# Vectors read into 16 partitions and doubled on the chip, and a list of steps of its own for each of five stretches

## The diff under test

The vectors are read into partitions 0 to 15 (`FAN`), all three behind one another, and a step VX copies them within the chip from 16 to 32, to 64 and to 128 partitions. VX is done in the stretches of groups 0 and 2 alone. In layer 0 the first vector's load moves from the start to VL, with the others. The shared list H_STEPS and the three M_STEPS lists become three whole lists, and all five lists have another order.

```diff
+FAN = 16
...
             def load_vector(layer, i):
                 v = (b_lin, ln_a, ln_b)[i]
-                sp.dma_start(vec[:, i, :], v[layer:layer + 1, :].to_broadcast([P, H])).then_inc(vec_loaded, 16)
+                sp.dma_start(vec[0:FAN, i, :], v[layer:layer + 1, :].to_broadcast([FAN, H])).then_inc(vec_loaded, 16)
+
+            def spread_vectors(layer, j):
+                sp.wait_ge(vec_spread[j - 1] if j > 1 else vec_loaded, (16 if j > 1 else 48) * (layer + 1))
+                n = FAN << (j - 1)
+                sp.dma_start(vec[n:2 * n, :, :], vec[0:n, :, :]).then_inc(vec_spread[j], 16)
...
-            load_vector(0, 0)
             load_adjacency(0, 0)
...
                         sp.wait_ge(w_split, SPLITS_W)
-                        for i in range(1, 3):
+                        for i in range(3):
                             load_vector(0, i)
+                    if kind == "VX" and first in (0, PER):
+
+                        spread_vectors(layer, step[1])
...
                         if t == 0:
-                            dve.wait_ge(vec_loaded, 48 * (layer + 1))
+                            dve.wait_ge(vec_spread[3], 16 * (layer + 1))
```

Of the lists, the lines that the text speaks of (before: H_STEPS stood at the head of the stretches of groups 0 to 2):

```diff
-H_STEPS = """
-    UC.0 HP.0.2 HK.0.5 TX.0.1 TX.1.1 HP.0.5 UC.1 S.5 U.0 HP.0.1 HP.0.3 T.0 HP.1.2 HK.0.1 HK.0.6 HP.0.6 EX HH.0.11
-    U.1 HA.0.d+b HP.1.4 HA.0.c+b EM HA.0.t+b HK.1.4 HL.0.11 TX.3.1 HP.0.7 adj HH.0.12 HL.0.12 EP HL.0.22 HH.0.22
-    TX.2.1 SA.0 ET TL.0 HK.1.5 HP.1.5 HP.0.4 T.3 TL.3 TL.1 HK.1.1 HA.1.d+b T.1 HP.1.1 TL.2 T.2 HL.0.21 SL.0 HH.0.21
...
+PLAIN_STEPS = """
+    TX.0.1 UC.0 U.0 U.1 SA.0 SA.1 HA.0.d+b HK.0.5 HA.0.c+b EM CP.0 TL.0 SL.0 HA.0.t+b TX.1.1 HP.0.2 S.5 T.0 VX.1 TX.3.1
+    VS.6 UC.1 HL.0.11 HK.0.1 HL.0.12 HL.0.22 EX HK.0.6 HH.0.11 HH.0.12 VS.7 EP HH.0.22 ET TL.3 TL.1 VX.2 VS.8 HA.1.d+b
...
+    HH.0.21 HH.1.11 V.3 HH.1.12 VS.3 HH.1.22 HP.1.7 HH.1.21 M.0.0.4 CE.0 M.1.0.4 adj C.1 CE.1 VD.5 VS.4 VS.5 VX.3 V.4
...
+NEXT_STEPS = """
...
+    HL.0.12 ET HH.0.22 VD.15 RES.0 HL.0.22 T.0 TL.0 HK.1.4 HK.1.5 TX.1.1 VS.4 VS.6 HK.1.1 adj HP.1.4 SA.1 VD.16 FA.3
+    HA.1.d+b HP.0.7 HP.1.5 HP.0.4 HP.1.1 TL.3 TL.1 TL.2 VX.2 VX.3 C.0 T.3 T.1 V.12 VS.8 HK.1.6 HL.0.21 HL.1.11 VD.4
...
 LAST_STEPS = """
...
-    HK.1.1 HL.0.21 CP.0 CP.1 HP.1.1 HA.1.d+b C.0 HH.1.11 CE.0 HK.1.6 C.1 HP.1.6 CE.1 RES.2 HL.1.11 F.0 HA.1.c+b
-    HP.1.3 HH.1.12 HP.1.7 FN.0 F.1 HL.1.12 HH.1.22 HH.1.21 CP.2 FN.1 HA.1.t+b FA.0 CP.3 FA.1 HA.1.e+b HL.1.22 RES.3
...
+    HL.0.21 RES.2 HK.1.1 HH.1.11 HA.1.d+b HP.1.5 HP.0.4 HP.1.1 CE.0 RES.3 C.0 C.1 CE.1 HP.1.6 HP.1.3 HP.1.7 HL.1.11 F.0
+    FN.0 F.1 HA.1.c+b HA.1.t+b HA.1.e+b HL.1.12 HL.1.22 HL.1.21 HK.1.6 HH.1.12 HH.1.22 HH.1.21 FN.1 CE.2 CE.3 C.2 C.3
```

More of the change, by code:

```diff
@@ L99 @@
-    R.2 V.10 VD.12 VS.10 X.3.2 S.2 R.3 VS.11 V.11 M.8.0.4 SL.0 N.2.2 WT.2 WB.2 VD.13 N.3.2 WBL.2 M.9.0.4 V.12 SY.1
-    SX.1 RL.0 RL.1 VS.12 V.13 RL.2 S.3 WA.2 VD.14 M.10.0.4 SA.1 WC.2 RL.3 VS.13 V.14 VD.15 WCL.2 M.11.0.4 VD.16
-    VS.14 SL.1 S.4 VL
-"""
-H_STEPS = """
-    UC.0 HP.0.2 HK.0.5 TX.0.1 TX.1.1 HP.0.5 UC.1 S.5 U.0 HP.0.1 HP.0.3 T.0 HP.1.2 HK.0.1 HK.0.6 HP.0.6 EX HH.0.11
-    U.1 HA.0.d+b HP.1.4 HA.0.c+b EM HA.0.t+b HK.1.4 HL.0.11 TX.3.1 HP.0.7 adj HH.0.12 HL.0.12 EP HL.0.22 HH.0.22
-    TX.2.1 SA.0 ET TL.0 HK.1.5 HP.1.5 HP.0.4 T.3 TL.3 TL.1 HK.1.1 HA.1.d+b T.1 HP.1.1 TL.2 T.2 HL.0.21 SL.0 HH.0.21
-    C.0 HL.1.11 HA.1.c+b HK.1.6 HH.1.11 SA.1 HA.1.t+b HH.1.12 SY.0 HH.1.22 HA.1.e+b HP.1.6 HP.1.3 HL.1.12 HL.1.22
-    HP.1.7 SX.0 HL.1.21 HH.1.21
@@ L111 @@
-"""
[L114 to L118, removed]
-"""
[L121 to L133, removed]
+    X.0.1 V.0 N.0.1 VS.0 VD.2 X.1.1 N.1.1 V.1 X.2.1 VS.1 VS.2 P.0 P.1 M.0.0.2 V.2 VD.3 N.2.1 WL.0 X.3.1 M.1.0.2 VD.4
@@ new lines @@
+    N.3.1 X.0.2 X.1.2 P.2 P.3 M.0.2.4 VS.3 V.3 VS.4 M.1.2.4 WL.1 V.4 VD.5 WT.0 VS.6 WBL.0 WA.0 WB.0 SA.0 VD.6 M.2.0.4
+    WL.2 VS.5 V.5 WC.0 S.0 VD.7 WCL.0 M.3.0.4 V.6 R.0 VD.8 R.1 V.7 VS.8 VS.9 VD.9 VS.10 SL.0 VS.7 WT.1 M.4.0.4 WB.1
+    WBL.1 V.8 M.5.0.4 N.0.2 N.1.2 A WA.1 XL.2.2 SY.0 VD.10 V.9 S.1 M.6.0.4 WC.1 WCL.1 R.2 R.3 XL.3.2 VD.11 M.7.0.4 S.2
+    RL.0 V.10 SA.1 M.8.0.4 WT.2 VD.12 X.2.2 X.3.2 SX.0 V.11 WB.2 M.9.0.4 N.2.2 VS.11 VD.13 WBL.2 V.12 N.3.2 RL.1 VS.12
+    VS.13 VD.14 WA.2 WC.2 WCL.2 SL.1 V.13 S.3 M.10.0.4 M.11.0.4 V.14 SY.1 VD.15 RL.3 RL.2 SX.1 VS.14 VL VD.16 S.4
@@ new lines @@
+"""
+PLAIN_STEPS = """
+    TX.0.1 UC.0 U.0 U.1 SA.0 SA.1 HA.0.d+b HK.0.5 HA.0.c+b EM CP.0 TL.0 SL.0 HA.0.t+b TX.1.1 HP.0.2 S.5 T.0 VX.1 TX.3.1
+    VS.6 UC.1 HL.0.11 HK.0.1 HL.0.12 HL.0.22 EX HK.0.6 HH.0.11 HH.0.12 VS.7 EP HH.0.22 ET TL.3 TL.1 VX.2 VS.8 HA.1.d+b
+    TX.2.1 HP.0.5 TL.2 T.3 T.1 HP.0.1 HP.0.3 HP.1.2 HP.0.6 HA.1.c+b HA.1.t+b HK.1.4 HK.1.5 HP.1.4 HP.0.7 HP.1.5 HP.0.4
+    HP.1.1 HL.0.21 C.0 HK.1.1 HP.1.6 HK.1.6 T.2 HL.1.11 HL.1.12 HA.1.e+b SY.0 SX.0 CP.1 CP.2 HL.1.22 HL.1.21 HP.1.3
+    HH.0.21 HH.1.11 V.3 HH.1.12 VS.3 HH.1.22 HP.1.7 HH.1.21 M.0.0.4 CE.0 M.1.0.4 adj C.1 CE.1 VD.5 VS.4 VS.5 VX.3 V.4
+    V.5 M.2.0.4 C.2 VD.6 M.3.0.4 F.0 RL.0 VD.7 SY.1 V.6 VD.8 V.7 FA.0 S.0 M.4.0.4 M.5.0.4 VD.9 CE.2 CP.3 F.1 F.2 V.8
+    V.9 VD.10 VS.9 VS.11 S.1 FA.1 M.6.0.4 VD.11 M.7.0.4 SX.1 S.2 VS.10 CE.3 V.10 VD.12 RL.1 VS.12 SL.1 C.3 FA.2 M.8.0.4
+    V.11 VD.13 F.3 V.12 M.9.0.4 VS.13 VD.14 FA.3 S.3 V.13 VD.15 M.10.0.4 M.11.0.4 V.14 RL.3 VD.16 RL.2 VS.14 A S.4
@@ new lines @@
+"""
+CHANGE_STEPS = """
+    SA.0 VX.3 UC.0 U.0 HK.0.5 HP.0.2 TX.1.1 U.1 UC.1 S.5 HK.0.1 HA.0.d+b HP.0.5 TX.3.1 EX SL.0 EM SA.1 SL.1 TX.0.1 adj
+    CP.0 HP.0.1 HP.0.3 HP.1.2 HK.0.6 HP.0.6 HA.0.c+b HA.0.t+b HP.1.4 HP.0.7 EP HP.1.5 HP.0.4 HH.0.11 HL.0.11 HH.0.12
+    HH.0.22 HL.0.12 T.0 T.3 HL.0.22 TL.0 TL.3 ET TL.1 T.1 HA.1.d+b HK.1.4 HK.1.5 HK.1.1 TX.2.1 TL.2 HL.0.21 HP.1.1
+    HA.1.c+b T.2 CP.1 C.0 HK.1.6 HL.1.11 HH.0.21 HH.1.11 SY.0 SX.0 V.3 HA.1.t+b HP.1.6 HH.1.12 HA.1.e+b HH.1.22 HH.1.21
+    VS.3 SY.1 WL.0 WA.0 HL.1.12 HP.1.3 HP.1.7 HL.1.22 VS.6 M.0.0.4 V.4 HL.1.21 CE.0 VS.4 VS.7 M.1.0.4 WA.1 VS.8 VS.9
+    VX.2 CP.2 VS.10 CE.1 M.2.0.4 WT.0 SX.1 VS.5 C.1 VD.5 V.5 WB.0 WBL.0 M.3.0.4 S.0 WL.1 F.0 F.1 VD.6 VD.7 WC.0 FA.0
+    WCL.0 V.6 V.7 M.4.0.4 M.5.0.4 C.2 FA.1 S.1 S.2 VX.1 VD.8 WB.1 RL.0 V.8 WL.2 RL.1 VD.9 WT.1 WBL.1 CE.2 M.6.0.4 C.3
+    WCL.1 WC.1 VD.10 V.9 VD.11 CE.3 CP.3 V.10 M.7.0.4 F.2 F.3 VS.11 VS.12 M.8.0.4 WT.2 RL.3 V.11 VD.12 V.12 RL.2 FA.2
+    FA.3 WA.2 WB.2 WBL.2 VD.13 VD.14 S.3 M.9.0.4 M.10.0.4 WCL.2 WC.2 M.11.0.4 S.4 VS.13 V.13 VS.14 V.14 A VD.15
@@ new lines @@
+"""
+NEXT_STEPS = """
+    UC.0 VS.14 SA.0 U.0 U.1 HP.0.2 UC.1 HA.0.d+b S.5 HK.0.5 VS.13 HK.0.1 EX VX.1 EM HH.0.11 SL.0 HA.0.c+b TX.0.1
+    HL.0.11 EP HP.0.5 HP.0.1 TX.3.1 VD.12 HK.0.6 HH.0.12 V.14 HA.0.t+b FA.0 HP.0.3 VD.13 TX.2.1 CP.0 HP.1.2 HP.0.6
+    HL.0.12 ET HH.0.22 VD.15 RES.0 HL.0.22 T.0 TL.0 HK.1.4 HK.1.5 TX.1.1 VS.4 VS.6 HK.1.1 adj HP.1.4 SA.1 VD.16 FA.3
+    HA.1.d+b HP.0.7 HP.1.5 HP.0.4 HP.1.1 TL.3 TL.1 TL.2 VX.2 VX.3 C.0 T.3 T.1 V.12 VS.8 HK.1.6 HL.0.21 HL.1.11 VD.4
+    HA.1.c+b HL.1.12 HA.1.t+b HA.1.e+b T.2 HH.0.21 HH.1.11 HH.1.12 HP.1.6 HP.1.3 HP.1.7 SY.0 VS.3 HH.1.22 HH.1.21 CP.1
+    CP.2 SX.0 HL.1.22 M.0.0.4 HL.1.21 CE.0 V.3 M.1.0.4 C.1 CE.1 VS.9 FA.2 V.4 VD.5 VS.12 VD.6 F.0 CP.3 M.2.0.4 M.3.0.4
+    VS.5 S.0 C.2 V.5 VD.7 V.6 VD.8 M.4.0.4 M.5.0.4 VD.14 VS.7 RES.1 CE.2 S.1 V.7 V.8 F.1 VD.9 VD.10 M.6.0.4 M.7.0.4 V.9
+    C.3 CE.3 VD.11 S.2 S.3 M.8.0.4 V.10 V.11 A M.9.0.4 V.13 F.2 F.3 M.10.0.4 M.11.0.4 VS.10 VS.11 SY.1 SX.1 SL.1 S.4
+    FA.1
@@ L134 @@
 """
 LAST_STEPS = """
-    HK.0.5 UC.0 HP.0.2 U.0 HP.0.5 S.5 HP.0.1 HP.0.3 HA.0.d+b UC.1 HK.0.1 U.1 HP.1.2 HH.0.11 HK.0.6 HL.0.11 HA.0.c+b
-    EX EM EP HP.0.6 HA.0.t+b HH.0.12 HL.0.12 HP.1.4 HL.0.22 HK.1.4 HH.0.22 ET HP.0.7 HK.1.5 HH.0.21 HP.1.5 HP.0.4
-    HK.1.1 HL.0.21 CP.0 CP.1 HP.1.1 HA.1.d+b C.0 HH.1.11 CE.0 HK.1.6 C.1 HP.1.6 CE.1 RES.2 HL.1.11 F.0 HA.1.c+b
-    HP.1.3 HH.1.12 HP.1.7 FN.0 F.1 HL.1.12 HH.1.22 HH.1.21 CP.2 FN.1 HA.1.t+b FA.0 CP.3 FA.1 HA.1.e+b HL.1.22 RES.3
-    HL.1.21 C.2 CE.2 CE.3 F.2 FR.0 FR.1 FA.2 F.3 C.3 FA.3
+    FA.3 HP.0.2 U.0 U.1 S.5 HA.0.d+b HP.0.5 UC.0 UC.1 HK.0.5 HK.0.1 HK.0.6 HK.1.4 HA.0.c+b EM HP.0.1 HL.0.11 EX HH.0.11
@@ L143 @@
+    HP.0.3 HP.1.2 EP HP.0.6 HP.1.4 HP.0.7 FA.0 HH.0.12 CP.0 HH.0.22 HK.1.5 HA.0.t+b CP.1 HL.0.12 HL.0.22 HH.0.21 ET
+    HL.0.21 RES.2 HK.1.1 HH.1.11 HA.1.d+b HP.1.5 HP.0.4 HP.1.1 CE.0 RES.3 C.0 C.1 CE.1 HP.1.6 HP.1.3 HP.1.7 HL.1.11 F.0
+    FN.0 F.1 HA.1.c+b HA.1.t+b HA.1.e+b HL.1.12 HL.1.22 HL.1.21 HK.1.6 HH.1.12 HH.1.22 HH.1.21 FN.1 CE.2 CE.3 C.2 C.3
+    FA.2 CP.2 CP.3 F.2 FR.0 FA.1 FR.1 F.3
 """
@@ L153, in regions @@
     assert groups == 4
-    h_steps = steps_of(H_STEPS)
-    return [(-1, steps_of(FIRST_STEPS)), (0, h_steps + steps_of(M_STEPS_PLAIN)),
-            (1, h_steps + steps_of(M_STEPS_CHANGE)), (2, h_steps + steps_of(M_STEPS_NEXT)), (3, steps_of(LAST_STEPS))]
+    return [(-1, steps_of(FIRST_STEPS)), (0, steps_of(PLAIN_STEPS)), (1, steps_of(CHANGE_STEPS)),
+            (2, steps_of(NEXT_STEPS)), (3, steps_of(LAST_STEPS))]
```

(1 more changed line is left out.)

## What the kernel has to compute

```python
h = jnp.maximum(_layernorm(x, axis=-1), 0.0)           # x: 128 graphs, 64 nodes, 768 wide
for l in range(2):
    m_left = jnp.einsum('bsh,oh->bso', h, W_left[l])
    m_right = jnp.einsum('bsh,oh->bso', h, W_right[l])
    u_left = jnp.einsum('bih,bjh->bij', h, m_left) / temper
    u_right = jnp.einsum('bih,bjh->bij', h, m_right) / temper
    u = u_left * adj_tri + u_left * diag_mask + u_right * jnp.swapaxes(adj_tri, 1, 2)
    delta_exp_u = jnp.exp(u) * adj
    attention = delta_exp_u / (jnp.sum(delta_exp_u, axis=2, keepdims=True) + 1e-10)
    h_lin = jnp.einsum('bsh,oh->bso', h, W_lin[l]) + b_lin[l]
    ctx = jnp.matmul(attention, h_lin)
    h = relu(_layer_norm(ctx, ln_a[l], ln_b[l]))
return x + h
```

## The kernel as it stood

| | |
|---|---|
| time, median of 3 runs | 422.4 us (421.49 to 422.4) |
| span of the profiled execution, its slowest core (core 0) | 430.2 us |
| spans of the eight cores in it | 420.2 to 430.2 us |
| median core of die 0 and of die 1 | 424.7 us, clock 0.930; 422.8 us, clock 0.939 |
| busy: PE, PEld, DVE, ACT, POOL | 357.8, 311.2, 313.8, 169.3, 175.3 us |
| moved by DMA | 46.99 MB, mean 109 GB/s |

### Profiler output for the unedited kernel

The page is one execution under the profiler, slowest core; times in us unless marked ns, Lnnn a source line. Parts: engine busy times, 40 slices in busy tenths (PEclk is TensorE's granted clock), DMA queues, the critical chain, the costliest instruction groups (busy, mean ns, idle before and its releaser), DMA issues.

```text
span 430.2 us, 4999 instructions; the slowest of 8 cores (420.2 to 430.2 us)
## 1 busy us (share of the span) xinstructions
PE 357.8 (83%) x1727; PEld 311.2 (72%) x1727; DVE 313.8 (73%) x513; ACT 169.3 (39%) x277; POOL 175.3 (41%) x135
## 2 busy tenths in 40 slices
PE   3886886979599999999998879789599959999920
PEld 1775765769598778889977658579598858899910
DVE  2658779987378955547999987686577883926797
ACT  2724433645164342344733523245434312114640
POOL 3412266960057451310585773560076531400162
PEclk9896996989979999999999889999889979999975
DMA  7986963478900055766038447746404451320023
GB/s 192 221 153 110 175 177 73 112 146 147 111 2 28 24 157 135 174 150 118 0 68 143 121 113 144 144 115 144 77 0 124 147 169 38 110 75 5 10 73 146
DMA packets 127960, 46.99 MB, mean 109 GB/s; under 512 B 85440, under 2 KB 122816, under 8 KB 127936
## 3 DMA queue, kind: packets, MB, share of 16 engines
q1 hardware_dynamic: 90480, 28.45, 31.4%
q10 hardware_dynamic: 37456, 18.22, 17.0%
HBM read 38.01 MB, written 8.13 MB: 107 GB/s over the span
## 4 chain that ended last, share of the span: by engine, by line
PE 29%; DVE 26%; DMA 19%; SPq 10%; issue 7%; ACT 5%; POOL 2%; ACTq 0%; DVEq 0%; POOLq 0%
PE pm L778 9%; SPq L501 9%; DMA side<-in_L_gnn_W_right_dram 8%; PE pu L902 7%; PE pm L902 6%; DMA side<-in_L_gnn_W_left_dram 5%; DMA rows<-in_L_gnn_W_lin_dram 4%; DVE hl L1117 4%; DVE wl L1117 3%; DVE wr L1117 2%; DVE side L1327 2%; PE pc L902 2%; DVE col L1331 2%; DVE gt L1117 2%; ACT wr L1009 2%
## 5 line engine op out<-in xcount | busy, mean ns | idle before, releaser
L778 PE MATMUL pm<-ht,wr 128*128 128x512 f32 x828 | 204.0, 404 | 22.1 <-DVE gt L1117 22.0
L778 PEld LDWEIGHTS pm<-ht,wr 128*128 128x128 f32 x828 | 160.0, 196 | 59.4 <-DVE gt L1117 26.2
L689 POOL TENSOR_TENSOR rows<-rows 128x384 f32<-128x384 f32 x44 | 53.2, 1227 | 81.8 <-DVE ht L1117 72.0
L720 POOL TENSOR_TENSOR wr<-side,wr 128x768 fp32r<-128x768 f32 x24 | 47.6, 1983 | 52.6 <-ACT wr L1009 52.3
L1009 ACT CAST wr<-side 128x768 fp32r<-128x768 f32 x40 | 33.4, 834 | 66.6 <-DMA side<-in_L_gnn_W_right_dram 26.0
L1117 DVE TENSOR_TENSOR gt<-pm,gt 128x512 fp32r<-128x512 f32 x48 | 32.4, 684 | 32.9 <-ACT gt L1018 32.8
L1018 ACT CAST gt<-pm 128x512 fp32r<-128x512 f32 x48 | 27.6, 581 | 38.5 <-PE pm L778 33.4
L709 POOL TENSOR_TENSOR col<-col,powers 128x1 f32<-128x1 f32 x16 | 13.0, 815 | 71.4 <-ACT col L1092 37.1
L739 POOL TENSOR_TENSOR hs<-rows,hs 128x768 fp32r<-128x768 f32 x16 | 34.2, 2158 | 4.3 <-ACT hs L977 4.3
L902 PE MATMUL pu<-wl,hs 128*128 128x384 f32 x144 | 29.4, 362 | 0.0
L902 PE MATMUL pm<-wl,hs 128*128 128x384 f32 x144 | 28.3, 340 | 0.8 <-ACT side L1045 0.8
(11 more groups left out here) (134 smaller groups left out, 497.3 us busy)
## 6 DMA issues: line engine op xcount, KB each, us to landing
side<-in_L_gnn_W_left_dram ACTq DMA_DIRECT2D x19, 384.0 KB, 5.3
side<-in_L_gnn_W_right_dram ACTq DMA_DIRECT2D x19, 384.0 KB, 5.1
side<-in_x_dram SPq DMA_DIRECT2D x13, 384.0 KB, 4.4
h_dram<-side SPq DMA_DIRECT2D x12, 384.0 KB, 4.8
rows<-h_dram SPq DMA_DIRECT2D x48, 96.0 KB, 5.4
rows<-in_L_gnn_W_lin_dram SPq DMA_DIRECT2D x40, 96.0 KB, 5.1
rows<-in_L_gnn_W_right_dram ACTq DMA_DIRECT2D x4, 384.0 KB, 4.1
out_dram<-side SPq DMA_DIRECT2D x4, 384.0 KB, 3.1
```

Source lines behind the costliest of these rows:

```text
L689: return nc.gpsimd.tensor_tensor(dst, a, b, op).then_inc(made, 1)
L720: nc.gpsimd.tensor_tensor(slot[:, LO], raw_side(n), slot[:, HI].bitcast(F32), ALU.subtract).then_inc(v_split, 1)
L778: last = nc.tensor.matmul(pm[:, k % M_BANKS, t0 * P:t1 * P], wr[:, k % RING, a, kc, :], ht[:, kc, t0:t1, b, :], start=(kc == 0 and n == 0) ...
```

## On the chip

Change in run time: -8.4%.

The changed kernel takes 387.1 us (median of 4 runs, 385.73 to 389.35) where the kernel before takes 422.4 us: a ratio of 0.9164, 95% interval 0.9124 to 0.9203. That is 35 us less, five to six times what was forecast.

What follows compares the result with a forecast made beforehand. Tensor engine busy 83% of the span, stopped by data where the change acts. 422.4 - 5.5 (stops) - 2 (start and end) + 1 (lists) = about 416 us, between 409.5 and 422.

Steps and rivals of the forecast that it cites:

- the term for the lists: Across all engines, the reordered lists shift waits both ways; 1 us was taken off the gain for it.
- The two stops at the attention product: TensorE's stops at the first attention product, groups 0 and 2: 10.5 us together falling to about 2, 5.5 us expected gain.
- The copies end no wait: Vectors are first used at CE.0, after the products, so the later copies should not end a wait; no size given.
- The start and the end, 1 us each: First vector's 384 KB leaves the start; at the end F.1 stands ahead of HL.1.11; estimated 1 us gain each.
- The strongest way to the other side: Waits at CE.0 or M's products make two new stops of 4 to 5 us: about 426 us; chance of slower 0.12.

## Afterwards

### Why the prediction was wrong

The prediction was 416 us, between 409.5 and 422, and the kernel takes 387.1. The way was right; the size was not.

**The main cause.** The step that failed is the term for the lists. They were taken to shift waits both ways, for a net loss of 1 us. Alone, with the vectors loaded as before, they take the kernel from 424.6 to 400.2 us, a gain of 5.6%. The larger part of that is VectorE's speed: its same 513 instructions take 280.3 us instead of 314.4 in the median core, because fewer of those that read two inputs from SBUF run beside GpSimd's large operations (45 instead of 69 in the changed kernel, where they are 26.1 us longer than their shortest instead of 51.1). The experiments show it from the other side: the kernel before, in its old order, falls from 424.6 to 397.9 us when GpSimd's large operations are cut to one column and the other columns left out, and still to 402.0 us when small operations fill most of GpSimd's time again. With the same cut in both, the changed kernel leads by 19.4 us instead of 35. By stretches, beside a kernel that has the new loading alone, the lists gain 31 us away from the attention products of groups 0 and 2, and 10 us when GpSimd's traffic is left out of both orders: some 21 us go with the traffic, some 10 us are order. How these 10 us divide over the waits was not tried.

One collision put back does not add up so simply: with GpSimd's first four sums moved to stand beside VectorE's work on `W_lin`, the first stretch grew from 79.0 to 82.8 us, while VectorE's lengthening in it was 8.7 us in both. It counts which instructions are lengthened, and fewer meetings and better placed ones were not told apart.

The Trainium skill, in "GPSIMD Engine Reference", section "1. Specifications", says that GpSimd shares its SBUF interfaces with VectorE, with contention for VectorE's instructions that have two SBUF inputs. The traces agree: such a form of 384 columns took 1,417 ns in the mean before and 578 ns after, while a form that reads one input from PSUM took 684 and 686 ns.

**The clock** was a term that the sum did not have. TensorE's 1,727 matmuls were busy for 355.1 us before and 342.1 us after in the median core, as the granted clock rose from 0.93 or 0.94 to 0.97 or 0.98; with the lists alone it was 346.8 us, and with GpSimd's operations cut in the old order 344.4 us. The mean granted clock of the median core was 0.936 before and with the new loading alone, 0.955 with the lists alone and 0.976 in the changed kernel. No run changed it alone, so these 13 us are counted here with what removed the stops.

**Where it could have been read.** Before, TensorE waited 22.0 us for VectorE's low parts `gt`, more than at the two stops that the prediction went by. After, it waited 5.2 and 2.7 us for them, and in the old order with GpSimd's operations cut 10.4 us (who waited for whom: us, times, longest; before, after, old order with the cut):

```profile
PE pm L778 <- DVE gt L1117: 22.0, 10, 5.7
```

```profile
PE pm L792 <- DVE gt L1131: 5.2, 3, 2.2
PE pu L885 <- DVE gt L1131: 2.7, 1, 2.7
```

```profile
PE pm L787 <- DVE gt L1126: 10.4, 3, 5.6
```

The part `gt` reads PSUM and took as long as before (684 and 686 ns); it came late. The groups by form point to a reason: 128x384 operations of one line took 539 ns with an input from PSUM and 1,417 ns with both from SBUF. The prediction went by the longest single stops and asked only what would remove those.

**The two stops at the attention product.** They were said to come from vector loads just put on the sync queue, 10.5 us together, to fall to 2 us, worth 5.5 us. The mechanism holds: where the old loads are kept behind the new lists, ScalarE waited 2.9 to 7.8 us over the eight cores for the exchanged attention in group 0, and with the new loading alone the stops in the old order shrink. The size came from one core: over the eight cores the two stops had medians of 1.1 and 4.8 us, together 5.9 and not 10.5, and the new loading alone left 0 and 2.0 us. Alone it gives about 3 us (0.8%). Behind the new lists the same loading is worth some 12 us, the step from a ratio of 0.9442 to 0.9164. There the old loads delayed the attention in group 0, by a stop of about 5 us, and in group 2 a weight side on ScalarE's own queue, which took 16.5 us to land instead of 7.1; ScalarE waited 7.0 us for it, and TensorE stopped for 5.6 us. Two slips of reading change little: 10.5 less 2 is 8.5, of which two thirds are 5.7; and the 4.85 us to landing are those of a turned load issued 8 us after the one whose issue took 5.83 us.

**The copies end no wait.** It was said that they come late enough for CE.0. That holds: no wait for the last copy shows on VectorE on any core, and the two larger copies took 4.5 and 5.5 us to land. SyncE itself waited 11.8 us on core 1 for the vectors and their copies, but has 0% of the chain that ended last.

**The start and the end, 1 us each.** The first vector's load leaving the start gained little: the first stretch is 91.3 us with the new loading alone, against 93.6 us before. The first stretch's 14.6 us come from the lists (79.5 us with the lists alone). The end gained 2.4 us, and the lists alone give it (26.4 us, against 28.9). The reason given for it was misread: F.1 does not stand ahead of HL.1.11 in the new list. HL.1.11 comes first in both lists, and F.1, which stood ahead of HL.1.12 already, moved ahead of HA.1.c+b and HH.1.12.

**The strongest way to the other side**, new stops at CE.0 or at the projections for 426 us, did not come about: TensorE waits 7.9 us for `gt` in the changed kernel instead of 22.0.

### What to carry to other kernels

Before costing a reordering, compare the mean of VectorE's two-input SBUF forms with that of like forms that read PSUM, and count how many of the former run beside GpSimd's large operations. In this kernel the surplus was what GpSimd cost, and an order, or a smaller operation of GpSimd, gave much of it back even though GpSimd itself was on the chain for 2%. Where TensorE waits in many small pieces for one engine, sum them before looking at the longest single stop, and read a stop on all eight cores before pricing it. Price a transfer's relief in the order that will run: the same loading was worth 3 us in a loose list and 12 us in a tight one.

### What the runs showed of the hardware

- One operation of VectorE of 128x384 with both inputs in SBUF took 0.55 us beside a quiet GpSimd and 1.2 to 2.2 us beside GpSimd's sums and low parts; an operation of a single column took 0.16 us in the median and up to 1.83 us. The wait is thus not in proportion to VectorE's own work.
- GpSimd's operations of one column, 134 of them at 635 ns, 85 us in all, left the lengthening where the cut alone had it (14.6 against 15.4 us). Some 55 of VectorE's instructions with two inputs in SBUF ran beside them in the mean core, and none was over 0.06 us longer than its shortest: it is the columns that GpSimd moves that count, not its busy time.
- Three loads of 384 KB on SyncE's queue, issued together with a weight load on ScalarE's queue, had that load land after 16.5 us. It landed after 7.1 us beside three of 48 KB, whose copies of 1,008 KB in all came later, with the same 46.99 MB moved over the kernel.
- Towards the end of a stop of 5.62 us the granted clock fell to 1.2 GHz, from 117.6 to 124.3 us, and the three products behind the stop took 1.30 us instead of 0.77.
